# Expert slots with the tokens stationary and the up weights moving in two float32r parts

## The chip, the cores and the metric

The kernel runs on one core of one Trainium2 chip. Its time is the device time of one launch in microseconds, as the median of several executions. The engines named here are PE (TensorE, matrix products; PEld is its weight load), ACT (ScalarE), DVE (VectorE), POOL (GpSimd) and SP (SyncE, which only issues DMAs). A profile is one execution recorded by the hardware.

## The reference

The program is a chain of eight layers on 1354 tokens of 256 numbers: four graph attention layers and between them four feed-forward layers. The change concerns two of them, L1_ffn and L2_ffn. Both are mixtures of 8 experts: each token goes to its 2 best experts, and the two results are weighted and added to the token.

```python
# L1_ffn, for one token x and one chosen expert e (D = 256, F = 1024)
h = relu(x @ W1[e] + b1[e])            # 256 -> 1024
y = h @ W2[e] + b2[e]                  # 1024 -> 256
# L2_ffn (hidden 512): the up product has 2 * 512 columns, a gate half and an up half
g = x @ Wgu[e] + bgu[e]
y = (silu(g[:512]) * g[512:]) @ Wd[e] + bd[e]
# both: out = x_resid + gate0 * y(first expert) + gate1 * y(second expert)
```

## The kernel before

**Slots.** Each of the two layers sorts its 2 x 1354 (token, expert) pairs by expert into 29 slots (`SLOTS`) of 128 rows, each slot of one expert. A slot is one pass through the expert. The expert's number of a slot stands in a tile, and each engine loads it into a register before it reads that expert's weights (`expert(k)`). The weights of all 8 experts lie in SBUF in `expert_w`: the up weights (`up_w`, 1 MB an expert) and the down weights (`down`).

**One slot, before.** POOL gathers the slot's 128 token rows from DRAM into `slot_x` (L1637). PE turns them (`turn_x`, L1325) and ACT copies the result into `slot_xt` (L1398). ACT and DVE each copy one half of the expert's up weights to a fixed place, `slot_w` (L1406, L1558). PE then computes the hidden values directly turned, with inner rows on the partitions (`up`): 16 products of full float32, each with a 128x128 block of weights stationary and the 128 tokens moving (L1344), and two bias products of bf16 over 12 partitions (L1338). The chip runs each full float32 product as two instructions, so L1344 is 32 instructions a slot. ACT and DVE apply the activation and split the values: a float32r part (`ht_hi`) and the rest (`ht_lo`). The down product (`down_`) uses three float32r products for each 128 inner rows (L522 to L524, in the helper `product`), with the down weights split into `down_hi` (ACT, L1412) and `down_lo` (DVE, L1564); in L1_ffn the second half of the inner rows goes as four products of full float32 instead (L1361). DVE copies the result into `slot_y` (L1589) and POOL scatters it to DRAM (L1641).

**Overlap.** There are two buffers by parity for `slot_w`, `slot_xt`, the hidden PSUM banks and the `ht` tiles. PE's order for slot k is: up of k, turn of k+1, down of k-1 (`step`, L1365). Slots 3 to 26 run in hardware loops of two slots.

**The start of the layer.** SP issues in order: the router's weights, the biases (`spread_biases`), the normalised rows to DRAM (`store_rows`, waits for the normalisation), the rest of the up weights (none is left in L1_ffn, two experts in L2_ffn) and the 8 down weights. Meanwhile PE, ACT and DVE compute the routing and with it the slots' rows (`slot_hot`, L1528, to `target_row`, L1551). ACT and DVE start the slots once all weights have landed (`w_loaded`).

Of the kernel before, what the change touches and what calls it, by code (L numbers as in the profile page):

```python
# [24 lines left out]
ALU = mybir.AluOpType  # L25
# [33 lines left out]
def build(nc, d, out, stages=STAGES):  # L59

    with ExitStack() as ctx:
# [49 lines left out]
        first, second = choice[:, 0], choice[:, 1]  # L111
        gate = keep("gate", [P, TILES, 2])
# [129 lines left out]
        slot_silu = Area(shared_at + 4 * E * 3072)("slot_silu", [P, BANK])  # L242
        m5 = Area(m_at + 4 * 4 * D)
# [175 lines left out]
        class ms:  # L419
# [746 lines left out]
        def nibble_tensor(pe):  # L1166
# [6 lines left out]
            for t in range(TILES):  # L1173
# [16 lines left out]
                for x, kh in (("L1_ffn", 8), ("L2_ffn", 4))}  # L1190
# [4 lines left out]
        moe_counts = dict(w_loaded=16 * 2 * E, b_spread=16 * 5, item_ready=len(TURNS) + 1, item_hi=len(TURNS), logits=1, gap=1, gap_exp=1, chosen=1, counted=1, placed=1,  # L1195
                          rows_stored=16, hot_ready=2, mapped=1, sources_ready=1, x_turned=SLOTS,
                          w_kept_s=SLOTS, w_kept_v=SLOTS, xt_ready=SLOTS, h_ready=2 * SLOTS, silu_kept=0, h_hi=SLOTS,
                          h_lo=SLOTS, down_hi_kept=SLOTS, down_lo_kept=SLOTS, h_kept_v=SLOTS, y_ready=SLOTS, y_kept=SLOTS,
                          y_scaled=NG)
# [37 lines left out]
        def load_down(q, x, e):  # L1237
            q.dma_start(down[x][:, e], d[MOE[x][2]][e].rearrange("(k p) n -> p k n", p=P)).then_inc(ml[x].w_loaded, 16)  # L1238
# [6 lines left out]
        def spread_biases(q, x):  # L1245
            q.wait_ge(b_placed, 48 * len(moe_layers))
            s, scratch = ml[x], bias_scratch[moe_layers.index(x)]
            blocks = scratch[:, 0:E * 8, :].rearrange("i (e b) n -> i e b n", b=4)
            for b in range(4):
                q.dma_start(bias12[3 * b:3 * b + 3].rearrange("i e c n -> i (e c) n"), blocks[:, :, b, :]).then_inc(  # L1250
                    s.b_spread, 16)
            q.dma_start(bias3[:].rearrange("i e (b n) -> i (e b) n", n=P), scratch[:, E * 8:E * 10, :]).then_inc(
                s.b_spread, 16)
# [19 lines left out]
        def moe_tensor(pe, x, rows_base):  # L1273
# [39 lines left out]
            HB = 8 if x == "L1_ffn" else 4  # L1313
# [8 lines left out]
            def turn_x(k, parity, half):  # L1322
                pe.wait_ge(s.x_loaded[parity], (half + 1) * 16)
                for kb in range(KD):
                    ins = pe.transpose(psum[:, 6, kb * P:(kb + 1) * P], slot_x[:, parity, kb * P:(kb + 1) * P], ident[:])  # L1325
                ins.then_inc(s.x_turned, 1)

            def up(k, parity, early=False):

                e = expert(k)  # L1330
                pe.wait_ge(s.xt_ready, begun["xt_ready"] + k + 1)
                pe.wait_ge(s.w_kept_s, begun["w_kept_s"] + k + 1)
                pe.wait_ge(s.w_kept_v, begun["w_kept_v"] + k + 1)
                if not early:
                    pe.wait_ge(s.h_lo, begun["h_lo"] + k - 1)
                    pe.wait_ge(s.h_kept_v, begun["h_kept_v"] + k - 1)
                for c in range(2):
                    pe.matmul(psum[:, 2 * parity + c, :], one(bias12[:, e, c, :]),  # L1338
                              block_of[:].rearrange("p b n -> p (b n)"), start=True, stop=False)
                    for b in range(4):  # L1340
                        o = psum[:, 2 * parity + c, b * P:(b + 1) * P]
                        at = (4 * c + b) * P
                        for kb in range(KD):
                            ins = pe.matmul(o, slot_w[parity][:, kb, at:at + P], slot_xt[:, parity, kb, :],  # L1344
                                            start=False, stop=b == 3 and kb == KD - 1)
# [1057 lines left out]
```

## Time and profile before

| | |
|---|---|
| time, median of 3 executions (lowest, highest) | 1427.79 us (1426.98, 1431.98) |
| the profiled execution's own time | 1425.36 us |
| its span | 1423.6 us |
| PE busy | 1178.6 us (83%) |
| DVE busy | 796.1 us (56%) |
| ACT busy | 516.7 us (36%) |
| share of L1344 in the chain that ended last | 16% |

In rows of the trace, the first number is the start in us from the start of the span, the second the duration of the group; "x16" is a count; the brackets at the end give the idle time of the engine just before and what ended it. A matmul's duration holds its latency too: in a row of equal products the time of one is the distance between two starts. "PEclk" is the granted clock of TensorE, 1.00 for 2.4 GHz and 0.50 for 1.2 GHz.

### The profile page before, as it was taken

The page shows a single profiled execution, that of the slowest core. Times are in us where ns is not written, and L with a number is a line of the kernel's source. Part 1 is how long each engine was busy: PE and PEld are TensorE (multiplying, and loading weights), DVE is VectorE, ACT ScalarE, POOL GpSimd, SP SyncE. Part 2 cuts the span into 40 slices and gives each one's busy share as a digit, 9 for nine tenths or more (in the row PEclk, how much of TensorE's full clock was granted, in tenths as well). Part 3 has the DMA queues.
Part 4 walks back from the last instruction along what each step waited for, and adds up shares of the span by engine and source line. Part 5 has one row for each costly group of instructions (what it writes and reads, how often), then busy time and mean ns, then how long its engine had stood idle before and what let it go on. Part 6 is the DMA issues. An engine that isn't in the chain of part 4 may idle for free.

```text
span 1423.6 us, 22709 instructions
## 1 busy us (share of the span) xinstructions
PE 1178.6 (83%) x7822; PEld 1033.9 (73%) x7823; DVE 796.1 (56%) x1819; ACT 516.7 (36%) x847; POOL 310.0 (22%) x270
## 2 busy tenths in 40 slices
PE   4926999569999993588499999569998998687998
PEld 3913898458888882578388888458987897586886
DVE  6876566634444444798645555374545467565443
ACT  2403333223333332465145555343334343344210
POOL 2022233012322220000123333102330332242001
PEclk9956999779999996689699999879999999798999
DMA  3422450630010012460611111311201420213000
GB/s 118 154 84 77 157 198 32 194 108 30 33 33 30 29 28 87 163 240 12 224 34 41 41 37 41 93 77 59 79 12 75 163 79 12 93 47 94 23 26 30
DMA packets 57210, 113.46 MB, mean 80 GB/s; under 512 B 9587, under 2 KB 40085, under 8 KB 56369
## 3 DMA queue, kind: packets, MB, share of 16 engines
q1 hardware_dynamic: 49489, 92.72, 18.9%
q0 software_dynamic: 7648, 19.77, 4.3%
q8 instruction: 45, 0.74, 0.2%
q14 instruction: 28, 0.23, 0.1%
HBM read 94.16 MB, written 18.29 MB: 79 GB/s over the span
## 4 chain that ended last, share of the span: by engine, by line
PE 63%; DVE 13%; issue 12%; DMA 5%; POOL 3%; ACT 2%; SPq 2%; DVEq 0%; POOLq 0%; ACTq 0%
PE psum L1344 16%; PE psum L522 12%; PE psum L524 10%; PE psum L523 10%; PE psum L1361 3%; PE psum L648 3%; PE psum L1338 3%; DMA adj_rows<-in_adj 1%; SPq L1238 1%; DVE pt_lo L920 1%; DVE normed L545 1%; DVE stats L529 1%; PE psum L1325 1%; DVE probs L880 1%; DVE probs L866 1%
## 5 line engine op out<-in xcount | busy, mean ns | idle before, releaser
L1344 PE MATMUL psum<-slot_xt,slot_w 128*128 128x128 f32 x1856 | 241.6, 284 | 0.0
L1344 PEld LDWEIGHTS psum<-slot_xt,slot_w 128*128 128x128 f32 x1856 | 219.4, 194 | 26.9 <-issue 26.9
L767 ACT CAST pt_hi<-psum 128x512 fp32r<-128x512 f32 (+1 forms) x165 | 87.3, 552 | 220.4 <-PE psum L648 173.6
L1014 POOL TENSOR_TENSOR probs<-probs,adj_rows 128x1354 f32<-128x1354 f32 x33 | 96.1, 2911 | 269.3 <-ACT probs L757 269.3
L920 DVE TENSOR_TENSOR pt_lo<-psum,pt_hi 128x512 fp32r<-128x512 f32 x132 | 81.0, 639 | 126.0 <-ACT pt_hi L767 125.9
L522 PE MATMUL psum<-values_hi,pt_hi 128*128 128x256 f32 x484 | 141.1, 292 | 10.3 <-DVE pt_lo L920 10.3
L524 PE MATMUL psum<-values_hi,pt_lo 128*128 128x256 f32 x484 | 136.8, 283 | 0.0
L523 PE MATMUL psum<-values_lo,pt_hi 128*128 128x256 f32 x484 | 136.4, 282 | 0.0
L1641 POOL DMA_INDIRECT y_rows<-slot_y,target_row x58 | 57.3, 988 | 297.5 <-DVE slot_y L1589 297.5
L567 PE MATMUL psum<-ident,normed 128*128 128x128 f32 x154 | 32.2, 372 | 95.9 <-DVE normed L545 79.7
L1412 ACT CAST down_hi<-expert_w 128x1024 fp32r x58 | 60.6, 1045 | 114.9 <-PE psum L1361 94.3
L522 PEld LDWEIGHTS psum<-values_hi,pt_hi 128*128 128x128 f32 x484 | 91.8, 190 | 11.8 <-issue 11.6
L567 PEld LDWEIGHTS psum<-ident,normed 128*128 128x128 f32 x154 | 25.4, 196 | 101.2 <-issue 81.3
L1564 DVE TENSOR_TENSOR down_lo<-expert_w,down_hi 128x1024 fp32r<-128x1024 f32 x58 | 71.1, 1225 | 48.8 <-ACT down_hi L1412 48.8
L1637 POOL DMA_INDIRECT slot_x<-x_rows,source_row x58 | 75.5, 1302 | 92.0 <-DVE source_row L1549 55.3
L523 PEld LDWEIGHTS psum<-values_lo,pt_hi 128*128 128x128 f32 x484 | 92.0, 190 | 0.0
L524 PEld LDWEIGHTS psum<-values_hi,pt_lo 128*128 128x128 f32 x484 | 91.7, 189 | 0.0
L648 PE MATMUL psum<-ident,probs 128*128 128x128 f32 x484 | 68.5, 281 | 24.1 <-ACT probs L757 18.9
L1589 DVE COPY slot_y<-psum 128x256 f32<-128x256 f32 x58 | 24.6, 425 | 96.8 <-PE psum L1361 93.2
L648 PEld LDWEIGHTS psum<-ident,probs 128*128 128x128 f32 x484 | 56.2, 145 | 27.2 <-ACT probs L757 13.8
L757 ACT ACTIVATE probs<-probs,neg_max 128x1354 f32<-128x1354 f32 x44 | 63.0, 1431 | 26.1 <-DVE neg_max L907 25.1
L1406 ACT COPY slot_w<-expert_w 128x1024 f32 x58 | 60.2, 1041 | 33.3 <-DMA expert_w<-in_L_ffn_W 19.7
(389 smaller groups left out, 2880.1 us busy)
## 6 DMA issues: line engine op xcount, KB each, us to landing
adj_rows<-in_adj SPq DMA_DIRECT2D x50, 677.0 KB, 4.5
expert_w<-in_L_ffn_W SPq DMA_DIRECT2D x16, 1024.0 KB, 10.6
expert_w<-in_L_ffn_Wgu SPq DMA_DIRECT2D x8, 1024.0 KB, 9.5
gathered<-y_rows SPq DMA_DIRECT2D x8, 512.0 KB, 5.6
expert_w<-in_L_ffn_Wd SPq DMA_DIRECT2D x8, 512.0 KB, 9.8
routed_raw<-in_f_routed_out SPq DMA_DIRECT2D x4, 1024.0 KB, 9.1
x_rows<-normed SPq DMA_DIRECT2D x2, 1408.0 KB, 6.7
in_raw<-in_f_in SPq DMA_DIRECT2D x2, 1024.0 KB, 7.7
```

What stands on the lines that cost most here:

```text
L522: eng.matmul(o, lhs[0], rhs[0], start=start, stop=False)
L523: eng.matmul(o, lhs[0], rhs[1], start=False, stop=False)
L524: return eng.matmul(o, lhs[1], rhs[0], start=False, stop=stop)
L648: ins = pe.transpose(psum[:, turn_bank(x, n_), j * P:(j + 1) * P], probs[:, r % NPROB, cols], ident[:])
L757: a.activation(probs[:, r % NPROB, 0:N], probs[:, r % NPROB, 0:N], ACT.Exp, bias=neg_max[:, r:r + 1], accum_out=row_sum[:, r:r + 1]).then_ ...
L767: a.copy(pt_hi[:, n_ % NPT, 0:w_], src).then_inc(s.pt_hi_ready, 1)
L920: v.tensor_tensor(pt_lo[:, n_ % NPT, 0:w_ * P], psum[:, turn_bank(x, n_), 0:w_ * P], pt_hi[:, n_ % NPT, 0:w_ * P].bitcast(F32), ALU.subtra ...
L1014: ins = p.tensor_tensor(probs[:, r % NPROB, 0:N], probs[:, r % NPROB, 0:N], adj_rows[:, r % NADJ, :], ALU.mult)
L1344: ins = pe.matmul(o, slot_w[parity][:, kb, at:at + P], slot_xt[:, parity, kb, :], start=False, stop=b == 3 and kb == KD - 1)
L1412: a.copy(down_hi[:], down[x][:, e, 0:4, :].rearrange("p o b n -> p (o b) n")).then_inc(s.down_hi_kept, 1)
L1564: v.tensor_tensor(down_lo[:], down[x][:, e, 0:4, :].rearrange("p o b n -> p (o b) n"), down_hi[:].bitcast(F32), ALU.subtract).then_inc(s.d ...
L1637: p.indirect_dma_start(slot_x[:, parity, :], None, x_rows, bass.IndirectOffsetOnAxis(source_row[:, k:k + 1], 0)).then_inc(s.x_loaded[parit ...
```

## The change

For each slot of both layers:

- **Up product.** The turned tokens (`xt_hi`, `xt_lo`) are stationary now, and the expert's weights move, 512 columns at a time, split into two float32r parts (`w_up_hi` by ACT, `w_up_lo` by DVE). That is 12 products a slot of 512 moving columns each, in place of the 32 instructions of 128. The biases come after them: a selector of 24 rows (`sel_rows`) picks the expert's three bf16 parts out of `bias_rows24`.
- **Activation and turning back.** The hidden values now have the tokens on the partitions. They go to `slot_h`, and PE turns them back in blocks of 128x128 (`turn_h`): 8 a slot in L1_ffn, 4 in L2_ffn. ACT copies them out of PSUM (`ht_hi`, `ht_rest`).
- **Down product.** In L1_ffn as before. In L2_ffn the split of the down weights and of the hidden values is gone, and four products of full float32 (8 instructions) stand in place of 12 of float32r.
- **Buffers.** `w_up_hi`, `w_up_lo`, `xt_hi`, `xt_lo` and the hidden banks are single. ACT writes a half of the next slot's `w_up_hi` only when PE has finished that half of this slot.
- **Start of the layer.** ACT issues the row store, behind its copies of the turned rows; SP goes straight from the biases to the weights. The slots no longer wait for the down weights, only the first down product does. `slot_hot` now lies over `normed`, so DVE waits for the row store before L1528's instruction.

PE, one slot in the hardware loop of L2_ffn, before: from the wait for the weight and token copies (`up`) on.

```order
L1335 REGISTER_ALU [waits moe_w_kept_v,moe_w_kept_s,moe_xt_ready]
L1338 ISA [waits moe_h_kept_v,moe_h_lo]
L1338 MATMUL psum<-block_of,bias_160 128x512
L1344 MATMUL psum<-slot_xt,slot_w_174 128x128 x8
L1338 ISA
L1338 MATMUL psum<-block_of,bias_160 128x512
L1344 MATMUL psum<-slot_xt,slot_w_174 128x128 x8
L1323 ISA
```

The same place now: the wait is for the split tokens and weights.

```order
L1340 ISA [waits moe_xt_lo]
L525 MATMUL psum<-w_up_hi,xt_hi 128x512 [waits moe_w_lo]
L526 MATMUL psum<-w_up_lo,xt_hi 128x512
L527 MATMUL psum<-w_up_hi,xt_lo 128x512
L525 MATMUL psum<-w_up_hi,xt_hi 128x512
L526 MATMUL psum<-w_up_lo,xt_hi 128x512
L527 MATMUL psum<-w_up_hi,xt_lo 128x512
L1344 ISA
L1344 MATMUL psum<-bias_rows_162,sel_rows 128x512
```

The 16 products (32 instructions) of a slot became 12, the bias moved behind its six products, and the first product waits for DVE's last pieces (`xt_lo`, `w_lo`). At the end of a slot stand, new, the turns back:

```order
L1369 ISA
L1369 MATMUL psum<-bias_rows_162,sel_rows 128x256
L1349 REGISTER_ALU
L1351 MATMUL psum<-ident,slot_h 128x128 [waits moe_h_kept]
L1351 MATMUL psum<-ident,slot_h 128x128 x3
```

DVE, one slot in the hardware loop of L2_ffn, before: the down split, the weight copy for the next slot, the gate product, the split of the hidden values.

```order
L1564 ISA [waits moe_down_hi_kept]
L1564 TENSOR_TENSOR down_lo<-expert_w,down_hi 128x1024
L1555 ISA
L1555 TENSOR_LOAD slot_expert
L1555 ISA x2
L1557 ISA
L1558 ISA [waits moe_h_ready]
L1558 COPY slot_w_173<-expert_w 128x1024
L1572 ISA
L1574 REGISTER_ALU [waits moe_h_ready]
L1580 TENSOR_TENSOR ht_rest<-psum,slot_silu 128x512 [waits moe_silu_kept,moe_y_ready]
L1581 REGISTER_ALU
```

Now: half of the next slot's weights, the gate product, the other half, the tokens of the next slot.

```order
L1572 ISA
L1573 ISA [waits moe_w_hi]
L1573 TENSOR_TENSOR w_up_lo<-expert_w,w_up_hi 128x2x512
L1583 ISA [waits moe_silu_kept]
L1584 TENSOR_TENSOR slot_h<-psum,slot_silu 128x512 [waits moe_h_ready]
L1568 TENSOR_LOAD slot_expert
L1568 ISA x2
L1572 REGISTER_ALU
L1573 ISA [waits moe_w_hi]
L1573 TENSOR_TENSOR w_up_lo<-expert_w,w_up_hi 128x2x512
L1577 REGISTER_ALU
L1578 TENSOR_TENSOR xt_lo<-psum,xt_hi 128x256 [waits moe_xt_hi]
```

The gate product (into `slot_h`) stands between two pieces that PE waits for before it can begin the next slot, and the copy of `slot_y` comes behind them.

SP at the start of L1_ffn, before: biases, row store, down weights.

```order
L1250 DMA bias_160<-bias_scratch 3x16x128 [waits b_placed]
L1250 DMA bias_160<-bias_scratch 3x16x128 x3
L1252 DMA bias_161<-bias_scratch 3x2048
L1257 DMA x_rows<-normed 128x11x256 [waits rows_normed]
L1238 DMA expert_w<-in_L_ffn_W 128x8x256 x8
```

ACT at the start of L1_ffn, now: the row store stands behind the copies of the turned rows.

```order
L1400 COPY mturned<-psum 128x2x256 [waits moe_item_ready] x5
L1400 COPY mturned<-psum 128x2x128 [waits moe_item_ready]
L1262 DMA x_rows<-normed 128x11x256 [waits rows_normed]
L1403 ACT_TABLE_LOAD
L1403 ACTIVATE best<-best 128x11 [waits moe_gap]
```

On SP the row store is gone from between the biases and the weights.

```diff
-        slot_w = [m2("slot_w0", [P, KD, 1024]), Area(normed_at)("slot_w1", [P, KD, 1024])]
...
+        w_up_hi = m2("w_up_hi", [P, KD, 1024], F32R)
+        w_up_lo = m2("w_up_lo", [P, KD, 1024], F32R)
...
+            def up(k):
                 e = expert(k)
...
+                pe.wait_ge(s.xt_lo, begun["xt_lo"] + k + 1)
                 for c in range(2):
...
+                    cols = slice(c * BANK, (c + 1) * BANK)
+                    pe.wait_ge(s.w_lo, begun["w_lo"] + k * 2 + c + 1)
+                    for kb in range(KD):
+                        product(pe, psum[:, c, :], pairs(xt_hi, xt_lo)(slice(None), kb, slice(None)),
+                                pairs(w_up_hi, w_up_lo)(slice(None), kb, cols), kb == 0, False)
+                    pe.matmul(psum[:, c, :], one(sel_rows[:, e, :]), bias_rows24[:, cols], start=False, stop=True).then_inc(
+                        s.h_ready, 1)
+            def turn_h(k):
+                for c in range(NH_):
+                    pe.wait_ge(s.h_kept, begun["h_kept"] + k * NH_ + c + 1)
+                    for j in range(4):
+                        ins = pe.transpose(psum[:, 3 + c, j * P:(j + 1) * P], slot_h[:, (4 * c + j) * P:(4 * c + j + 1) * P],
+                                           ident[:])
+                    ins.then_inc(s.h_turned, 1)
+            def down_(k):
                 e = expert(k)
...
+                pe.wait_ge(s.ht_kept, begun["ht_kept"] + k + 1)
+                if split:
+                    pe.wait_ge(s.ht_lo, begun["ht_lo"] + k + 1)
+                    pe.wait_ge(s.down_lo, begun["down_lo"] + k + 1)
                 if not isinstance(k, int) or k > 0:
                     pe.wait_ge(s.y_kept, begun["y_kept"] + k)
...
+                o = psum[:, 5, 0:D]
+                for b in range(split):
+                    product(pe, o, pairs(ht_hi, ht_lo)(slice(None), slice(b * P, (b + 1) * P)),
+                            pairs(down_hi, down_lo)(slice(None), b, slice(None)), b == 0, False)
+                for b in range(split, HB):
+                    pe.matmul(o, ht_rest[:, (b - split) * P:(b - split + 1) * P], one(down[x][:, e, b, :]), start=b == 0, stop=False)
+                pe.matmul(o, one(sel_rows[:, e, :]), bias_rows24[:, 1024:1024 + D], start=False, stop=True).then_inc(s.y_ready, 1)
+            def step(k, parity, half, last=False):
+                up(k)
                 if not last:
                     turn_x(k + 1, 1 - parity, half + parity)
...
+                down_(k - 1)
+                turn_h(k)
...
+            store_rows(a, x, rows_at[x])
...
+            def up_hi(k, c, first=False):
+                cols, e = slice(c * BANK, (c + 1) * BANK), expert(k)
+                if not first:
+                    a.wait_ge(s.h_ready, begun["h_ready"] + k * 2 + c - 1)
+                a.copy(w_up_hi[:, :, cols], up_w[:, e, :, cols].rearrange("p o k n -> p (o k) n")).then_inc(s.w_hi, 1)
+            def keep_x(k):
                 a.wait_ge(s.x_turned, begun["x_turned"] + k + 1)
...
+                a.copy(xt_hi[:], psum[:, 2, 0:D].rearrange("p (k n) -> p k n", k=KD)).then_inc(s.xt_hi, 1)
+            def active(k, c):
+                a.wait_ge(s.h_ready, begun["h_ready"] + k * 2 + c + 1)
+                if x == "L1_ffn":
+                    a.activation(slot_h[:, c * BANK:(c + 1) * BANK], psum[:, c, :], ACT.Relu).then_inc(s.h_kept, 1)
+                else:
+                    a.activation(slot_silu[:], psum[:, 0, :], ACT.Silu).then_inc(s.silu_kept, 1)
...
+            def keep_h(k):
+                if split:
+                    a.wait_ge(s.h_turned, begun["h_turned"] + k * NH_ + 1)
+                    a.copy(ht_hi[:], psum[:, 3, :]).then_inc(s.ht_hi, 1)
+                a.wait_ge(s.h_turned, begun["h_turned"] + (k + 1) * NH_)
+                a.copy(ht_rest[:], psum[:, 2 + NH_, :]).then_inc(s.ht_kept, 1)
+            def step(k, first=False, last=False):
+                active(k, 0)
                 if not last:
...
+                    up_hi(k + 1, 0)
+                if NH_ == 2:
+                    active(k, 1)
                 if not last:
...
+                    up_hi(k + 1, 1)
+                    keep_x(k + 1)
+                if split:
+                    split_down(k, first)
+                keep_h(k)
...
+            v.wait_ge(s.rows_stored, begun["rows_stored"] + 16)
...
+            def up_lo(k, c):
+                cols, e = slice(c * BANK, (c + 1) * BANK), expert(k)
+                v.wait_ge(s.w_hi, begun["w_hi"] + k * 2 + c + 1)
+                v.tensor_tensor(w_up_lo[:, :, cols], up_w[:, e, :, cols].rearrange("p o k n -> p (o k) n"),
+                                w_up_hi[:, :, cols].bitcast(F32), ALU.subtract).then_inc(s.w_lo, 1)
+            def keep_x(k):
+                v.wait_ge(s.xt_hi, begun["xt_hi"] + k + 1)
+                v.tensor_tensor(xt_lo[:], psum[:, 2, 0:D].rearrange("p (k n) -> p k n", k=KD), xt_hi[:].bitcast(F32),
+                                ALU.subtract).then_inc(s.xt_lo, 1)
+            def gated(k):
+                v.wait_ge(s.silu_kept, begun["silu_kept"] + k + 1)
+                v.wait_ge(s.h_ready, begun["h_ready"] + k * 2 + 2)
+                v.tensor_tensor(slot_h[:, 0:BANK], psum[:, 1, :], slot_silu[:], ALU.mult).then_inc(s.h_kept, 1)
...
+            def step(k, parity, half, first=False, last=False):
                 if not last:
...
+                    up_lo(k + 1, 0)
+                if x == "L2_ffn":
+                    gated(k)
+                if not last:
+                    up_lo(k + 1, 1)
+                    keep_x(k + 1)
+                if not first:
+                    keep_y(k - 1, 1 - parity, half)
+                if split:
+                    split_down(k)
+                    keep_h(k)
...
-                    store_rows(sp, x, rows_at[x])
```

## Rows read from the trace of the kernel before

**Rows 1.** Stretches of 25 us: busy us of each engine (count), clock, DMA.
```profile
625.00:650.00 25.00, 20.68 (x173) 19.85 (x173) 24.76 (x41) 17.14 (x24) 0.00 (x0) 1.00 0.23 80
825.00:850.00 25.00, 25.00 (x184) 21.20 (x184) 14.15 (x20) 14.34 (x20) 9.09 (x8) 1.00 0.11 37
```
**Rows 2.** Timeline, DVE: copies of a slot's result, two of each layer.
```profile
313.53 0.42 DVE L1589 COPY slot_y<-psum 128x256 f32<-128x256 f32 x1 [3.09 <-PE psum L1361]
...
539.57 0.42 DVE L1589 COPY slot_y<-psum 128x256 f32<-128x256 f32 x1 [2.86 <-PE psum L1361]
...
906.54 0.42 DVE L1589 COPY slot_y<-psum 128x256 f32<-128x256 f32 x1
...
912.53 0.42 DVE L1589 COPY slot_y<-psum 128x256 f32<-128x256 f32 x1 [3.63 <-PE psum L524]
```
**Rows 3.** Timeline, PE: one slot of L2_ffn, from bias to the next bias.
```profile
853.32 0.39 PE L1338 MATMUL psum<-block_of,bias 12*128 12x512 bf16 x1
...
853.64 2.05 PE L1344 MATMUL psum<-slot_xt,slot_w 128*128 128x128 f32 x16
...
855.62 0.39 PE L1338 MATMUL psum<-block_of,bias 12*128 12x512 bf16 x1
...
857.82 0.38 PE L1325 MATMUL psum<-ident,slot_x 128*128 128x128 f32 x2
...
858.35 0.39 PE L522 MATMUL psum<-down_hi,ht_hi 128*128 128x256 f32 x1
...
859.97 0.39 PE L1338 MATMUL psum<-block_of,bias 12*128 12x512 bf16 x1
```
**Rows 4.** Timeline, PE: float32r products of 512 columns, full float32, turns.
```profile
154.00 0.39 PE L523 MATMUL psum<-q_lo,q_hi 128*128 128x512 f32 x1
154.23 0.39 PE L524 MATMUL psum<-q_hi,q_lo 128*128 128x512 f32 x1
...
470.82 1.89 PE L1361 MATMUL psum<-expert_w,ht_rest 128*128 x8
...
472.65 0.39 PE L1338 MATMUL psum<-block_of,bias 12*128 12x512 bf16 x1
...
628.67 1.42 PE L648 MATMUL psum<-ident,probs 128*128 128x128 f32 x11 [1.08 <-ACT probs L757]
```
**Rows 5.** Timeline, ACT and DVE: handing over in a slot.
```profile
304.54 0.37 ACT L1398 COPY slot_xt<-psum 128x256 f32<-128x256 f32 x1 [1.92 <-PE psum L1325]
305.19 1.04 ACT L1412 CAST down_hi<-expert_w 128x1024 fp32r x1 [0.28 <-issue]
...
853.52 1.04 ACT L1412 CAST down_hi<-expert_w 128x1024 fp32r x1 [0.80 <-PE psum L524]
...
854.72 1.23 DVE L1564 TENSOR_TENSOR down_lo<-expert_w,down_hi 128x1024 fp32r<-128x1024 f32 x1 [0.87 <-ACT down_hi L1412]
...
855.80 0.60 ACT L1423 ACTIVATE slot_silu<-psum 128x512 f32<-128x512 f32 x1 [0.29 <-PE psum L1344]
```
**Rows 6.** DMA issues of the page: count, KB each, us from issue to landing.
```profile
x_rows<-normed SPq DMA_DIRECT2D x2, 1408.0 KB, 6.7
```
**Rows 7.** Timeline, all engines: how the slots begin in L1_ffn and L2_ffn.
```profile
263.80 21.47 SPq L1238 DMA_DIRECT2D expert_w<-in_L_ffn_W  x8
...
267.54 0.37 ACT L1390 COPY mturned<-psum 128x256 f32<-128x256 f32 x1 [0.48 <-PE psum L567]
...
279.62 0.82 DVE L1528 TENSOR_TENSOR slot_hot<-place_slot,split_pos_b 128x638 bf16<-128x638 bf16 x1
...
294.43 0.66 PE L1325 MATMUL psum<-ident,slot_x 128*128 128x128 f32 x2 [8.55 <-DMA slot_x<-x_rows,source_row]
...
295.50 1.99 ACT L1406 COPY slot_w<-expert_w 128x1024 f32 x2 [19.72 <-DMA expert_w<-in_L_ffn_W]
...
297.90 0.60 PE L1338 MATMUL psum<-block_of,bias 12*128 12x512 bf16 x1 [2.81 <-ACT slot_xt L1398]
...
712.39 0.60 PE L1338 MATMUL psum<-block_of,bias 12*128 12x512 bf16 x1 [0.55 <-ACT slot_xt L1398]
```

More of the change, by code:

```diff
@@ L1194, in build @@
         TURNS = list(range(0, TILES, 2))
[L1195 to L1199, printed above, removed]
+        H_CHUNKS_OF = {"L1_ffn": 2, "L2_ffn": 1}
+        SPLIT_DOWN = {"L1_ffn": True, "L2_ffn": False}
+        moe_counts = dict(w_loaded=16 * E, down_loaded=16 * E, b_spread=16 * 6, sel_ready=1, item_ready=len(TURNS) + 1, item_hi=len(TURNS),
+                          logits=1, gap=1, gap_exp=1, chosen=1, counted=1, placed=1, rows_stored=16, hot_ready=2, mapped=1,
+                          sources_ready=1, x_turned=SLOTS, w_hi=2 * SLOTS, w_lo=2 * SLOTS, xt_hi=SLOTS,
+                          xt_lo=SLOTS, h_ready=2 * SLOTS, silu_kept=0, h_kept=2 * SLOTS, h_turned=2 * SLOTS, ht_hi=SLOTS,
+                          ht_lo=SLOTS, ht_kept=SLOTS, down_hi=SLOTS, down_lo=SLOTS, y_ready=SLOTS, y_kept=SLOTS, y_scaled=NG)
         for i, x in enumerate(moe_layers):
@@ L1324, in turn_x @@
                 for kb in range(KD):
-                    ins = pe.transpose(psum[:, 6, kb * P:(kb + 1) * P], slot_x[:, parity, kb * P:(kb + 1) * P], ident[:])
+                    ins = pe.transpose(psum[:, 2, kb * P:(kb + 1) * P], slot_x[:, parity, kb * P:(kb + 1) * P], ident[:])
                 ins.then_inc(s.x_turned, 1)
-            def up(k, parity, early=False):
+            def up(k):
                 e = expert(k)
[L1331 to L1336, printed above, removed]
-                for c in range(2):
[L1338 to L1345, printed above, removed]
-                    ins.then_inc(s.h_ready, 1)
@@ L1356, in down_ @@
-                pe.matmul(o, ones3[:], one(bias3[:, e, :]), start=True, stop=False)
-                for b in range(4):
-                    ins = product(pe, o, pairs(ht_hi, ht_lo)(slice(None), parity, slice(b * P, (b + 1) * P)),
-                                  pairs(down_hi, down_lo)(slice(None), b, slice(None)), False, b == HB - 1)
-                for b in range(4, HB):
-                    ins = pe.matmul(o, ht_rest[:, parity, (b - 4) * P:(b - 3) * P], one(down[x][:, e, b, :]),
-                                    start=False, stop=b == HB - 1)
@@ L1425, in keep_hi @@
-            def keep_hi(k, parity, early=False):
-                if x == "L2_ffn":
-                    a.wait_ge(s.h_kept_v, begun["h_kept_v"] + k + 1)
-                    if not early:
-                        a.wait_ge(s.y_ready, begun["y_ready"] + k - 1)
-                    a.copy(ht_hi[:, parity, :], ht_rest[:, parity, :]).then_inc(s.h_hi, 1)
-            def step(k, parity, early=False, last=False):
-                keep_down(k - 1, early=isinstance(k, int) and k == 1)
+            split, NH_ = SPLIT_DOWN[x], H_CHUNKS_OF[x]
@@ new lines, in active, with split_down @@
+            def active(k, c):
[4 more added lines that the diff above has]
+                    a.activation(slot_silu[:], psum[:, 0, :], ACT.Silu).then_inc(s.silu_kept, 1)
+            def split_down(k, first=False):
+                e = expert(k)
+                if first:
+                    a.wait_ge(s.down_loaded, begun["down_loaded"] + 16 * E)
+                else:
+                    a.wait_ge(s.y_ready, begun["y_ready"] + k)
+                a.copy(down_hi[:], down[x][:, e, 0:4, :].rearrange("p o b n -> p (o b) n")).then_inc(s.down_hi, 1)
```

213 lines of the change are left out of this document (79 added, 134 removed).

## Prediction

> **What bounds the kernel now.** I read the stretches of 25 us first. In the middle of both layers' slots PE is busy 25.00 of 25 us at clock 1.00 while DVE is busy 14.2 us and ACT 14.3 us (L2_ffn) [rows 1]: PE sets the pace. The copies of the slots' results give the pace: in L1_ffn 27 slots from 313.53 to 539.57, that is 8.37 us a slot; the last slot of L2_ffn ends 5.99 us behind the one before [rows 2]. One slot of L2_ffn on PE takes 6.65 us: up to the turn of the next tokens 4.50 us (two halves of 2.30 and 2.20 us, each with a bias product that holds PE 0.32 us), turn and down bias 0.53 us, twelve float32r products and the change of type 1.62 us [rows 3]. The 8 full float32 instructions of L1_ffn's down product take 1.83 us [rows 4]. The starts of the layers are bound otherwise: ACT waits 19.7 us for weights in L1_ffn, and PE's first turn waits for the gather [rows 7]. Outside the two layers nothing is touched.
>
> **PE's work for a slot.** Two neighbouring float32r products of 512 columns start 0.23 us apart; eleven turns in a row last 1.42 us, of which some 0.27 us is one's own latency, so 0.11 us each [rows 4]. A half of the new up is 6 x 0.23 = 1.37 us and a bias of 0.32 us, so 1.68 us, and up is 3.36 us plus 0.1 us for the change of type: 3.45 us in place of 4.50 us. Turning back costs 8 x 0.11 = 0.86 us in L1_ffn and 0.43 us in L2_ffn. The rest stays in L1_ffn (8.37 - 4.50 = 3.87 us). In L2_ffn the 1.62 us become 8 full float32 instructions, 1.83 us [rows 4], so 2.36 us with turn and bias. PE's sum is 3.45 + 3.87 + 0.86 = 8.18 us in L1_ffn; I take 8.15 us (bounds 7.9 and 8.4, by how many of the five changes of type cost 0.1 us). In L2_ffn it is 3.45 + 2.36 + 0.43 = 6.25 us. If PE stayed the bound, the layers would gain 0.2 and 0.4 us a slot.
>
> **The chain that the single buffers make.** The next slot's up weights can be split only after this slot's half is done, and PE needs all of them and the split tokens before it goes on. From PE's first up product of slot k, with the handing-over times of rows 5:
> - first half and bias done, ACT starts: 1.37 + 0.21 (bias streaming) + 0.15 = 1.73 us (ACT's silu starts 0.18 us behind the start of the product that follows its half: 855.80 against 855.62 [rows 3, 5]).
> - activation, then the load of the expert's number: 0.65 us (304.54 to 305.19). At 2.38.
> - `w_up_hi`, first half, the same 1024 elements as L1412: 1.04 us. At 3.42. DVE 0.16 us behind (853.52 + 1.04 = 854.56, 854.72). At 3.58.
> - `w_up_lo`, first half: 1.23 us, the next instruction 1.14 us behind its start. At 4.72.
> - L2_ffn only: gate product, with the register load behind it 0.65 us. At 5.37.
> - `w_up_lo`, second half: 1.14 us (its `w_up_hi` is done at 4.4). At 6.51.
> - `xt_lo`, 128x256 from PSUM like L1589: 0.42 us [rows 2]. At 6.93. PE some 0.25 us behind. At 7.18.
>
> So L2_ffn is no longer bound by PE (6.25) but by this chain: 7.18 us a slot, 0.53 us more than before. Bounds: 6.9 us if each hand-over costs 0.05 us, 7.4 us if each costs 0.2 us. What waits behind it: nothing but the next slot's up on PE; `slot_y` comes behind the chain on DVE and the scatter behind that, both with most of a slot to spare. In L1_ffn there is no gate product, but ACT has the second activation between its two halves: the second `w_up_hi` ends at 5.02, `w_up_lo` starts at 5.18, `xt_lo` ends at 6.74, PE could start at 7.0, and it is busy until 8.15. The new work of ACT (two activations, two `w_up_hi`, `xt_hi`, `down_hi`, two copies of turned values, 5.7 us) and of DVE (5.2 us) hides there behind PE; `ht_lo` is ready at about 10.3 us, and the down product that needs it starts at 8.15 + 3.8 = 12.0 us. This cover is 1.2 us wide for the up and 1.7 us for the down. The adds of POOL (selector instead of `block_of`) lie before the routing is done and cost nothing.
>
> **Start and end of the layers.** L1_ffn: the slots no longer wait for the down weights, and these start earlier: SP issues them behind the biases instead of at 263.80 [rows 7], some 3.5 us. The gather that PE waited for until 294.43 came through a full DMA system; with the weights done near 292 I put its landing just behind, at 292.4. Then `xt_hi` and `xt_lo` (0.70 + 0.37 + 0.04 + 0.42 + 0.25 us, the first from the low clock) let up begin at 294.2 in place of 297.90: -3.7 us. L2_ffn: its gather was late by nothing, so the split of the tokens and a slightly late store (below) make it +1.5 us against 712.39. The first slot then waits for the chain at the low clock: +0.5 and +0.15 us. At the end, the last slot of L1_ffn has the turned copies behind the down split: +0.3 us. In L2_ffn there is no split to wait for: 0.5 + 0.2 + 0.6 + 0.2 for turn and copy, 1.8 for the products, so 3.3 in place of 5.99 us [rows 2]: -2.7 us.
>
> **The row store.** This is the cost that the trace doesn't show: the store now waits for ACT's last copy (267.54, so issued near 268.0) and competes with the down weights, and DVE waits for it before `slot_hot` (279.62) [rows 7]. Before, it stood ahead of the weights and landed 6.7 us behind its issue [rows 6]. Alone that would be 274.7, with 4.9 us to spare: the lower bound is nothing. If it gets half of the traffic, its 1.4 MB need as much time again: store and weights, 9.8 MB, took from 263.4 to 295.4, so 1.4 MB are some 4.6 us, and it lands at 279.3; I take 1 us of delay in each layer, since this is nearest to a tie. The upper bound is that it lands with the last weights, near 292: 12 us in L1_ffn, of which the gather, free of them then, gives 3 back, and about 5 us in L2_ffn.
> The Trainium skill (DMA: Bandwidth & Descriptors, section "Queues, rings and completion order") says that each DMA engine takes turns between the queues with work, a whole packet at a time, and that SP and ACT have a queue each. By that rule the store gets its half, and the sum is as I have it; the gather of 128 rows, which PE awaited 8.6 us [rows 7], would speak for the later landing. No row shows the two hardware queues side by side.
>
> **The sum.** L1_ffn: -3.7 (start) + 0.5 - 27 x 0.23 = -6.2 + 0.3 = -9.1 us. L2_ffn: +1.5 + 0.15 + 27 x 0.53 = 14.3 - 2.7 = +13.3 us. Together +4.2 us. On the profiled execution's own 1425.36 us that makes 1429.6 us; the median of the runs shown stands 2.43 us above it, so 1432 us. With the bounds of the slots, L1_ffn moves by -6.8 and +6.8 us, L2_ffn by -7.6 and +5.9 us. A change of less than 0.5% (7 us) can't be told from none here.
>
> **Rivals.**
> - *Both layers keep to PE.* If ACT and DVE hand over faster than in rows 5, or PE's queue hides the wait, L2_ffn runs at 6.25 us: 27 x -0.40 = -10.8 in place of +14.3 us, and the total is 1432 - 25 = 1407 us. For it: PE is the bound everywhere in these stretches now. Against it: it needs 0.93 us out of a chain in which busy time alone (1.58 + 0.60 + 1.04 + 1.14 + 0.62 + 1.14 + 0.42 = 6.54 us) exceeds 6.25. A half-way case, L2_ffn at 6.8 and L1_ffn at 7.95, gives 1432 - 10 - 5 = 1417 us. 0.13 for both.
> - *The store is late.* It decides from the moment at which it lands behind 279.62. With the upper bound in both layers less what I have counted: 1432 + 8 + 4 = 1444 us. For it: the weights fill the DMA engines, and the gather was slow. Against: a queue of its own. 0.22.
> - *The clock falls in L2_ffn*, where PE now waits 0.9 us in each 7.2 us. Each slot would then run its 6.25 us at half speed, in all 27 x 3 to 5 us: 1513 us and more. Against it: from 625 to 650 PE is busy only 20.68 of 25 us and its clock is 1.00 [rows 1], with waits of 1.08 us before each group of turns [rows 4]. 0.03.
> - *The parts don't move at the price of float32r.* Then up would cost twice as much, and both layers lose over 2 us a slot, 1550 us. Against it: the same kind of product, with the same helper, runs at 0.23 us [rows 4]. 0.01.
>
> **How the numbers follow.** The forecast has 0.61. Within it the time lies in 1423 to 1441 us, a third of it above 1435. Faster by over 0.5% (under 1420.7) takes 0.13 of the first rival and 0.06 of the forecast: 0.19. Slower by over 0.5% (above 1434.9) takes 0.20 of the forecast, 0.2 of the store and 0.04 of the last two: 0.43. Within: 0.38. The range of 8 in 10 reaches from the half-way case to the late store: 1418 to 1446 us.
>
> **What would show it.** PE's up of a slot at 3.4 us with 0.23 us between products; in L1_ffn PE busy throughout and 8.15 us between copies of `slot_y`; in L2_ffn an idle time of 0.9 us a slot before the first up product, released by DVE's `xt_lo`, and 7.2 us between the copies; clock 1.00 in both; no wait, or one of about 1 us, of DVE before `slot_hot`; L1_ffn's first up near 294. Wrong it would be if that wait is long, if PE has no idle time in L2_ffn, or if it has some in L1_ffn, where a longer chain would take 27 x its excess over 8.15 us.

## The result, and the profile after

The changed kernel takes 1449.98 us (median of 4 executions, 1444.01 to 1453.0); beside it the kernel before took 1427.97 us. The ratio is 1.0144 (95% interval 1.0102 to 1.0185): 22 us slower, where the prediction had 4 us slower and a range that ended at 1446 us. The profiled execution took 1447.62 us with a span of 1445.9 us, PE busy 1184.9 us (82%), DVE 838.6 us (58%), ACT 591.6 us (41%).

Stretches of both layers' slots, changed kernel (bounds and length of the stretch, then busy us of PE, PEld, DVE, ACT, POOL with counts, then the granted clock, DMA share, GB/s):

```profile
400.00:450.00 50.00, 50.00 (x271) 37.23 (x270) 30.21 (x36) 33.20 (x49) 13.56 (x13) 1.00 0.10 31
825.00:850.00 25.00, 22.87 (x101) 15.11 (x101) 13.11 (x18) 12.14 (x18) 5.89 (x6) 1.00 0.10 33
```

PE is busy throughout in L1_ffn, but no longer in L2_ffn; before, it was busy 25.00 of 25 us there [rows 1]. The clock is 1.00 (2.4 GHz) in both.

The copies of the slots' results on DVE, changed kernel, first and last but one of L1_ffn, then first, last but one and last of L2_ffn:

```profile
314.99 0.42 DVE L1600 COPY slot_y<-psum 128x256 f32<-128x256 f32 x1 [0.33 <-PE psum L1369]
...
541.25 0.43 DVE L1600 COPY slot_y<-psum 128x256 f32<-128x256 f32 x1 [5.08 <-PE psum L1369]
...
731.37 0.41 DVE L1600 COPY slot_y<-psum 128x256 f32<-128x256 f32 x1
...
931.87 0.42 DVE L1600 COPY slot_y<-psum 128x256 f32<-128x256 f32 x1 [1.37 <-PE psum L1369]
...
935.44 0.42 DVE L1600 COPY slot_y<-psum 128x256 f32<-128x256 f32 x1 [3.14 <-PE psum L1369]
```

Against [rows 2]: 27 slots of L1_ffn take 226.26 us (226.04 before), 8.38 us each. 27 slots of L2_ffn take 200.50 us; before, from 727.14 to 906.54, it was 179.40 us. That is 7.43 us a slot in place of 6.64 us, and 21.1 of the 22.3 us between the two profiles' spans. The first of these copies in L2_ffn, kernel before:

```profile
727.14 0.43 DVE L1589 COPY slot_y<-psum 128x256 f32<-128x256 f32 x1
```

One slot of L1_ffn on PE, changed kernel (start, duration, instruction):

```profile
458.30 0.47 PE L525 MATMUL psum<-w_up_hi,xt_hi 128*128 128x512 f32 x1
458.62 0.40 PE L526 MATMUL psum<-w_up_lo,xt_hi 128*128 128x512 f32 x1
458.85 0.40 PE L527 MATMUL psum<-w_up_hi,xt_lo 128*128 128x512 f32 x1
...
459.54 0.40 PE L527 MATMUL psum<-w_up_hi,xt_lo 128*128 128x512 f32 x1
459.87 0.39 PE L1344 MATMUL psum<-bias_rows,sel_rows 24*128 24x512 bf16 x1
460.18 0.50 PE L525 MATMUL psum<-w_up_hi,xt_hi 128*128 128x512 f32 x1
460.52 0.39 PE L526 MATMUL psum<-w_up_lo,xt_hi 128*128 128x512 f32 x1
...
462.09 0.44 PE L1331 MATMUL psum<-ident,slot_x 128*128 128x128 f32 x2
...
465.84 1.09 PE L1351 MATMUL psum<-ident,slot_h 128*128 128x128 f32 x8
466.69 0.47 PE L525 MATMUL psum<-w_up_hi,xt_hi 128*128 128x512 f32 x1
```

Between products the distance is 0.23 us, as forecast. But the last one before a bias holds 0.33 us, the bias 0.31 us and the first one behind it 0.34 us. The first product of the slot, behind the full float32 turns (L1351), holds 0.32 us. A half takes 1.90 us and the whole up 3.79 us (458.30 to 462.09), not 3.45 us.

One slot of L2_ffn on PE, ACT and DVE, changed kernel, the chain that the prediction set up:

```profile
828.74 0.49 PE L525 MATMUL psum<-w_up_hi,xt_hi 128*128 128x512 f32 x1 [0.73 <-DVE xt_lo L1578]
...
830.75 0.60 ACT L1426 ACTIVATE slot_silu<-psum 128x512 f32<-128x512 f32 x1 [2.12 <-PE psum L1344]
...
831.60 2.20 ACT L1414 CAST w_up_hi<-expert_w 128x1024 fp32r x2 [0.25 <-issue]
...
832.79 1.23 DVE L1573 TENSOR_TENSOR w_up_lo<-expert_w,w_up_hi 128x1024 fp32r<-128x1024 f32 x1 [3.85 <-ACT w_up_hi L1414]
...
833.93 0.68 DVE L1584 TENSOR_TENSOR slot_h<-psum,slot_silu 128x512 f32<-128x512 f32 x1
834.53 1.21 DVE L1573 TENSOR_TENSOR w_up_lo<-expert_w,w_up_hi 128x1024 fp32r<-128x1024 f32 x1
...
835.66 0.42 DVE L1578 TENSOR_TENSOR xt_lo<-psum,xt_hi 128x256 fp32r<-128x256 f32 x1
...
836.22 0.49 PE L525 MATMUL psum<-w_up_hi,xt_hi 128*128 128x512 f32 x1 [0.70 <-DVE xt_lo L1578]
```

The chain runs as forecast and PE waits 0.70 us at its end, released by `xt_lo`. It is 7.48 us long here. Silu starts 2.01 us behind PE's first product (forecast 1.73), `w_up_hi` 0.85 us behind Silu (forecast 0.65); the rest, from `w_up_hi` to PE's next first product, is 4.62 us in place of 4.80 us.

The routing of both layers, DVE, changed kernel: the first instruction that needs the router's sums, and `slot_hot`, which waits for the row store.

```profile
275.84 0.25 DVE L1489 TENSOR_TENSOR router_sb<-psum,router_b 128x88 f32<-128x88 f32 x1 [11.76 <-PE psum L1286]
...
283.96 0.82 DVE L1540 TENSOR_TENSOR slot_hot<-place_slot,split_pos_b 128x638 bf16<-128x638 bf16 x1
...
702.53 0.82 DVE L1540 TENSOR_TENSOR slot_hot<-place_slot,split_pos_b 128x638 bf16<-128x638 bf16 x1 [1.30 <-DMA x_rows<-normed]
```

The store takes 12.6 us from issue to landing (median of two), against 6.7 [rows 6], and costs 1.30 us in L2_ffn.

### The profile page after: what moved, and what is told of

Read it like the earlier page. It is cut to its first block, busy times and chain, and to the rows that moved or that the text cites. A ratio compares the mean times of both kernels' runs of the same rounds, so it can differ in the third digit from the quotient of the medians.

```text
span 1445.9 us, 21090 instructions
## 1 busy us (share of the span) xinstructions
PE 1184.9 (82%) x6894; PEld 977.9 (68%) x6895; DVE 838.6 (58%) x1848; ACT 591.6 (41%) x963; POOL 295.5 (20%) x266
## 4 chain that ended last, share of the span: by engine, by line
PE 59%; DVE 14%; issue 13%; DMA 5%; ACT 4%; POOL 3%; DVEq 2%; SPq 0%; POOLq 0%; ACTq 0%
PE psum L525 15%; PE psum L527 13%; PE psum L526 13%; PE psum L1368 3%; PE psum L651 3%; PE psum L1344 3%; ACT w_up_hi L1414 2%; PE psum L1351 2%; DMA adj_rows<-in_adj 1%; DVE pt_lo L923 1%; DVE w_up_lo L1573 1%; PE psum L570 1%; DVE stats L532 1%; DMA x_rows<-normed 1%; DVE probs L883 1%
## 5 line engine op out<-in xcount | busy, mean ns | idle before, releaser
L1573 DVE TENSOR_TENSOR w_up_lo<-expert_w,w_up_hi 128x1024 fp32r<-128x1024 f32 x116 | 141.7, 1223 | 179.4 <-ACT w_up_hi L1414 179.4
L1414 ACT CAST w_up_hi<-expert_w 128x1024 fp32r x116 | 121.3, 1047 | 43.8 <-DVE target_row L1563 26.6
L525 PE MATMUL psum<-w_up_hi,xt_hi 128*128 128x512 f32 x232 | 104.5, 450 | 23.8 <-DVE xt_lo L1578 23.8
L1368 PE MATMUL psum<-expert_w,ht_rest 128*128 x464 | 111.6, 384 | 0.8 <-ACT ht_rest L1441 0.8
L526 PE MATMUL psum<-w_up_lo,xt_hi 128*128 128x512 f32 x232 | 92.9, 400 | 0.0
L527 PE MATMUL psum<-w_up_hi,xt_lo 128*128 128x512 f32 x232 | 92.9, 400 | 0.0
L1368 PEld LDWEIGHTS psum<-expert_w,ht_rest 128*128 128x128 f32 x464 | 84.9, 192 | 10.6 <-issue 1.2
L1653 POOL DMA_INDIRECT slot_x<-x_rows,source_row x58 | 65.6, 1132 | 93.4 <-DVE source_row L1561 62.7
L525 PEld LDWEIGHTS psum<-w_up_hi,xt_hi 128*128 128x128 f32 x232 | 44.4, 191 | 50.5 <-DVE w_up_lo L1573 22.8
## 6 DMA issues: line engine op xcount, KB each, us to landing
x_rows<-normed ACTq DMA_DIRECT2D x2, 1408.0 KB, 12.6
```

Of the source, the lines that this page charges most:

```text
L525: eng.matmul(o, lhs[0], rhs[0], start=start, stop=False)
L526: eng.matmul(o, lhs[0], rhs[1], start=False, stop=False)
L527: return eng.matmul(o, lhs[1], rhs[0], start=False, stop=stop)
L1368: pe.matmul(o, ht_rest[:, (b - split) * P:(b - split + 1) * P], one(down[x][:, e, b, :]), start=b == 0, stop=False)
L1414: a.copy(w_up_hi[:, :, cols], up_w[:, e, :, cols].rearrange("p o k n -> p (o k) n")).then_inc(s.w_hi, 1)
L1573: v.tensor_tensor(w_up_lo[:, :, cols], up_w[:, e, :, cols].rearrange("p o k n -> p (o k) n"), w_up_hi[:, :, cols].bitcast(F32), ALU.subtra ...
```

## Experiments

Each edit is to the changed kernel. "Slot" is the mean over 25 slots between copies of `slot_y`.

**Biases first.** The products keep their order; only the biases move ahead of them.

```diff
+                for c in range(2):
+                    pe.matmul(psum[:, c, :], one(sel_rows[:, e, :]), bias_rows24[:, c * BANK:(c + 1) * BANK], start=True, stop=False)
                 pe.wait_ge(s.xt_lo, begun["xt_lo"] + k + 1)
...
-                    pe.matmul(psum[:, c, :], one(sel_rows[:, e, :]), bias_rows24[:, cols], start=False, stop=True).then_inc(
-                        s.h_ready, 1)
```

> The changed kernel with the two bias products of a slot's up step issued first, before the wait for xt_lo, and the twelve split products behind them. Theory A (each change of operand type on TensorE, f32r to bf16 and back, costs some 0.1 us beside the products' own 0.23 and the bias's 0.31): L1 slot 8.38 -> about 8.2 us (one pair of changes fewer), L2 slot 7.48 -> about 7.1 (both biases lie in the 0.7 us in which TensorE waited for xt_lo anyway, and the first half ends 0.4 earlier on the chain), profile 1447.6 -> about 1431. Rival B (no price of a type change, the 0.1 us belong to the end and start of a bank): L1 stays at 8.38, L2 gains the bias's own 0.31 alone, 7.17, profile about 1439. Rival C (L2 is not bound by the chain through the first half's end): L2 stays at 7.48 and the time at 1442 to 1448.

Measured: L1_ffn 8.11 us a slot, L2_ffn 7.21 us, 1433.25 us (ratio to the kernel before 1.0037, 1.0016 to 1.0057). PE in L1_ffn:

```profile
452.69 0.60 PE L1338 MATMUL psum<-bias_rows,sel_rows 24*128 24x512 bf16 x2
453.22 0.51 PE L525 MATMUL psum<-w_up_hi,xt_hi 128*128 128x512 f32 x1
453.56 0.40 PE L526 MATMUL psum<-w_up_lo,xt_hi 128*128 128x512 f32 x1
...
455.88 0.39 PE L527 MATMUL psum<-w_up_hi,xt_lo 128*128 128x512 f32 x1
456.11 0.38 PE L1331 MATMUL psum<-ident,slot_x 128*128 128x128 f32 x2
```

Twelve products stand in one row now, none between the two halves costs more than 0.23 us, and the step from a float32r product to a turn (0.23 us) is free. Up is 3.42 us, 0.37 us less; the eight turns ahead of it now hold PE 1.03 us instead of 0.85 us, so the slot gains 0.27 us. The bank rival is excluded: the end of one half and the start of the next cost nothing. That is theory A in L1_ffn. In L2_ffn the gain of 0.21 us is less than A's 0.4: Silu starts 1.69 us behind the first product instead of 2.01, but the biases don't hide. They come behind the turns back, whose wait for the gate product is new (0.37 to 0.50 us), and behind 0.2 to 0.6 us in which PE waits for nothing that the profile shows; they end as `xt_lo` does, or later. PE loads the expert's number in that place; that this load fills the time is not shown.

**Up biases left out.**

```diff
-                    pe.matmul(psum[:, c, :], one(sel_rows[:, e, :]), bias_rows24[:, cols], start=False, stop=True).then_inc(
-                        s.h_ready, 1)
...
+                    ins.then_inc(s.h_ready, 1)
```

> The changed kernel with the up step's bias products left out in both layers (the first layer's and gate's biases are not added). Theory A (type changes cost 0.1 us each): the up step of L1 falls from 3.79 to about 2.86 us, L1 slot 8.38 -> 7.45, L2 slot 7.48 -> 7.06 (chain 0.42 shorter), profile 1447.6 - 25 - 11 = about 1411. Rival B (a bias product costs its own 0.31 us and nothing beside): L1 slot 7.75, L2 slot 7.17, profile about 1422.

Measured: 7.39 and 7.01 us, 1408.48 us. The two bias products cost 0.99 us a slot of L1_ffn, 0.50 each, where one's own distance is 0.31: theory A. PE in L1_ffn:

```profile
462.59 0.49 PE L525 MATMUL psum<-w_up_hi,xt_hi 128*128 128x512 f32 x1
462.91 0.40 PE L526 MATMUL psum<-w_up_lo,xt_hi 128*128 128x512 f32 x1
...
465.46 0.38 PE L1331 MATMUL psum<-ident,slot_x 128*128 128x128 f32 x2
```

Up is 2.87 us. The 0.32 us of the first product stay without any bias: they come from the full float32 turns before it.

**A fixed selector row.**

```diff
-                    pe.matmul(psum[:, c, :], one(sel_rows[:, e, :]), bias_rows24[:, cols], start=False, stop=True).then_inc(
+                    pe.matmul(psum[:, c, :], one(sel_rows[:, 0:1, :]), bias_rows24[:, cols], start=False, stop=True).then_inc(
```

> The changed kernel whose up-bias products take a fixed row of the selector (expert 0's bias for every slot) instead of the one that a register names. Theory A (the 0.1 us before and behind the bias products are the change of operand type): up step 3.79 and L1 slot 8.38 us, unchanged. Rival B (they come from the register in the address of the stationary operand): up step about 3.5, L1 slot 8.1 us, time 8 us less.

Measured: 8.40 and 7.42 us, the last product before a bias still holds 0.33 us; 1453.34 us. Theory A. The register in the address costs nothing. What no run takes apart: a bias product differs from its neighbours in its type and also in its rows (24 partitions in place of 128). In favour of the type: the first product behind the turns, with 128 partitions on both sides, costs 0.09 us more as well.

**One register load a slot.**

```diff
-            def up_hi(k, c, first=False):
-                cols, e = slice(c * BANK, (c + 1) * BANK), expert(k)
+            def up_hi(k, c, e, first=False):
+                cols = slice(c * BANK, (c + 1) * BANK)
...
             def step(k, first=False, last=False):
+                if not last:
+                    e = expert(k + 1)
                 active(k, 0)
                 if not last:
-                    up_hi(k + 1, 0)
+                    up_hi(k + 1, 0, e)
```

and the same in DVE's `step`.

> The changed kernel with the expert's number loaded into a register once a slot on ScalarE and on VectorE, ahead of the wait for the first half, instead of once before each half's weight copy. Theory A (the load stands on L2's chain: 0.25 us of issue between Silu and w_up_hi, 0.1 between the two w_up_hi copies): L2 slot 7.48 -> 7.2 to 7.3, profile about 1441; L1 as it is, TensorE-bound at 8.38. Rival B (0.25 us is what follows an activation anyway): no change, 1447.

Measured: L2_ffn 7.07 us a slot, L1_ffn 8.38 us, 1436.67 us (1.0054, 1.0029 to 1.0078). ACT:

```profile
827.94 0.60 ACT L1426 ACTIVATE slot_silu<-psum 128x512 f32<-128x512 f32 x1 [1.73 <-PE psum L1344]
...
828.43 1.04 ACT L1414 CAST w_up_hi<-expert_w 128x1024 fp32r x1
```

From Silu to `w_up_hi` it is 0.49 us in place of 0.85 us; all of the gain a slot (0.36) is this one load: every other step of the chain is the same within 0.01 us. That holds for the step behind the gate product too, 0.60 us with DVE's load in it and without. Theory A, and more than it expected.

**A second pair of split up weights in L2_ffn,** in the quarter of `expert_w` that L2_ffn's smaller down weights leave free.

```diff
+        spare = Area(shared_at + 4 * E * (UP + 4 * D))
+        HI = [w_up_hi, spare("w_up_hi2", [P, KD, 1024], F32R)]
+        LO = [w_up_lo, spare("w_up_lo2", [P, KD, 1024], F32R)]
...
-                    a.wait_ge(s.h_ready, begun["h_ready"] + k * 2 + c - 1)
+                    a.wait_ge(s.h_ready, begun["h_ready"] + k * 2 + c + 1 - 2 * SETS[x])
```

ACT prepares both halves ahead of its Silu, DVE both ahead of its gate product.

> The changed kernel with a second pair of tiles for the split up weights in L2_ffn (every other slot uses it), so that ScalarE and VectorE prepare slot k+1 while slot k's products run; L1_ffn as in the changed kernel. Theory A (L2 is bound by the chain through the single pair of tiles: half's end, Silu, w_up_hi, w_up_lo, gate, w_up_lo, xt_lo): TensorE's idle 0.7 us in front of a slot goes, L2 slot 7.48 -> 6.84 us (its busy time), 27 x 0.64 = 17 us less, profile about 1430, which is still 0.2 us a slot above the kernel before. Rival B (ScalarE and VectorE slow each other or TensorE down, or the turned tokens bind): L2 slot at least 7.2 us, profile 1440 or more.

Measured: L2_ffn 6.57 us a slot, L1_ffn 8.40 us, 1422.79 us (0.9957, 0.9934 to 0.998). PE is busy throughout:

```profile
825.00:850.00 25.00, 25.00 (x110) 16.56 (x108) 14.45 (x19) 13.41 (x20) 7.56 (x8) 1.00 0.13 42
```

Theory A. The slot is 0.27 us shorter than it expected: a busy time counts the latency at the end of a row of products. By distances between starts one slot is up 3.77, turn 0.27, down 1.83, bias 0.21 and turns back 0.41 us, 6.5 us in all. With this alone the change is 0.4% faster than the kernel before (5 us; the interval reaches from 0.2% to 0.7%).

**The row store back on SP.**

```diff
-            store_rows(a, x, rows_at[x])
...
                     spread_biases(sp, x)
+                    store_rows(sp, x, rows_at[x])
```

> The changed kernel with the row store issued by the SP queue between the biases and the expert weights, as in the kernel before. Theory A (on ScalarE's queue the store shares the transfer engines with the weights that SP has already issued, and lands 12 to 13 us after its issue instead of 7): it lands 6 to 8 us after its issue, VectorE's wait in front of slot_hot (1.3 us in L2, 0.3 to 0.5 in L1) goes, L2's start is 1.3 us shorter, the slots stay at 8.38 and 7.42 us, profile 1.5 to 2 us less. Rival B (the weights, issued later, now bind the start of the slots): ScalarE waits for w_loaded and nothing is gained.

Measured: the store lands 6.7 us behind its issue, DVE doesn't wait before `slot_hot` in either layer, ACT doesn't wait for weights, and the slots are 8.40 and 7.42 us; 1451.91 us (1.0147, 1.0123 to 1.0171). The wait went, as theory A says, and L2_ffn's first up product comes 35.96 us behind the last attention product instead of 37.15. But its first `slot_y` comes 53.41 us behind, in the first profile 53.00, and no total of this kernel shows 1.3 us.

**The changed kernel again.**

> The changed kernel once more. Theory A (the 3.2 us that its first profile lost between the last attention product and the router's sum belong to that execution's clock and not to the kernel): a second execution can show 15.9 us for this stretch instead of 19.1, with the slots at 8.38 and 7.42 us again, 1444 to 1450. Rival B (the kernel's own order, the weights issued 1.6 us earlier, makes it): 19.1 us again.

Measured: 1449.12 us (1.0115, 1.0089 to 1.014); slots 8.40 and 7.42 us. From the last attention product to `router_sb` it is 15.88 us in this profile, 19.07 us in the first; the kernel before had 15.89 us. Theory A. The router's products on PE, first profile and this one:

```profile
267.05 1.71 PE L1286 MATMUL psum<-router_raw,mturned 128*128 128x8 f32 x8
```

```profile
270.35 0.96 PE L1286 MATMUL psum<-router_raw,mturned 128*128 128x8 f32 x8
```

Eight take 1.71 us at the lower clock, 0.96 us at the higher. In this profile it was L2_ffn's routing that took longer (DVE sat idle 10.57 us before `router_sb`, 7.63 in the first), so the total is no lower. Of the twelve profiles of this document four show 18.8 to 19.1 us for the stretch in L1_ffn, and eight, the kernel before among them, 15.9 to 16.0 us.

**All three, and L2_ffn's down product split as well.**

> The changed kernel with the three edits together: bias products first, one register load a slot, a second pair of split up weight tiles in L2. If L1 is bound by TensorE and by the type changes alone: L1 slot 8.11 as with the biases first. If L2 with two pairs is bound by TensorE: the slot falls by the same type changes from 6.57 to 6.3 us. Time 1422.8 (two pairs alone) - 7 - 7 = about 1409. Rival: in L2 ScalarE or VectorE now binds (their busy time is 3.7 and 4.6 us a slot) or the turned tokens do, and the slot stays at 6.5 or more: about 1416.

Measured: 8.11 and 6.30 us a slot, 1407.29 us (0.9835, 0.9799 to 0.9871), as expected.

> The three edits together, and L2's down product split into twelve f32r products of 256 columns (as the kernel before had it) instead of four f32 products in two parts each. TensorE: 12 x 0.12 = 1.44 us plus the spacings at the type changes instead of 1.83, so L2 slot 0.2 to 0.3 us below the three edits without it, 27 x 0.25 = 7 us: about 1402. Rival: VectorE, whose work a slot rises from 4.6 to some 5.9 us, or its chain ht_hi, ht_lo before down, holds TensorE up: no gain or a loss of up to 5 us.

Measured: 8.11 and 6.37 us, 1408.37 us (0.9862, 0.9835 to 0.989): no gain. PE has 1.5 us of idle time in 25 (0.2 us with the three edits alone), and the busy time of DVE rises from 14.58 to 20.98 us. Most of PE's idle time lies in every second slot, ahead of the biases:

```profile
825.68 0.69 DVE L1602 TENSOR_TENSOR slot_h<-psum,slot_silu 128x512 f32<-128x512 f32 x1
...
826.42 0.66 PE L1358 MATMUL psum<-ident,slot_h 128*128 128x128 f32 x4
...
827.66 0.60 PE L1344 MATMUL psum<-bias_rows,sel_rows 24*128 24x512 bf16 x2 [0.58 <-issue]
```

The turns begin as DVE's gate product ends (825.68 + 0.69), and the 0.58 us come behind them. That fits the rival, but the profile names no wait for DVE in front of the biases, and no run settles it.

**The same, and the row store on SP.**

> As the run with the split down product, and the row store back on the SP queue. Expected 1.5 to 2 us less than without it (the waits of 0.4 and 1.3 us in front of slot_hot), about 1400; rival: no difference.

Measured: 1410.57 us (0.9856, 0.9833 to 0.9878), slots 8.11 and 6.37 us: no difference, the rival.

The version with three edits beats both kernels: it is 22 us under the one before.

## Why the prediction was wrong

| step, us | forecast | measured in the first profile |
|---|---|---|
| L1_ffn, start | -3.2 | +0.3 |
| L1_ffn, 27 slots | -6.2 | +0.2 |
| L1_ffn, last slot | +0.3 | +0.4 |
| L2_ffn, start | +1.7 | +2.2 |
| L2_ffn, 27 slots | +14.3 | +21.1 |
| L2_ffn, last slot | -2.7 | -2.4 |
| the other layers | 0 | +0.5 |
| sum | +4.2 | +22.3 |

L1_ffn's start is taken from the last attention product to the first `slot_y`, L2_ffn's from the last `slot_y` of L1_ffn to its own first. The rows of the starts hold for this execution only: from the last attention product to L2_ffn's first `slot_y` it is 53.00 us here, 57.43 us in the second profile and 50.64 us before. Of the 18.1 us between forecast and measurement the slots make 13.2 us, and L1_ffn's start 3.5 us.

- **The mechanism stood.** L1_ffn stays bound by PE, L2_ffn turns from PE to the chain through the single pair of tiles, and a second pair takes it back to PE (shown).
- **PE's up product, "3.36 us plus 0.1 us for the change of type: 3.45 us", failed.** It measured 3.79 us. The sum priced one change of type where there are four, 0.1 us each: behind the turns, ahead of each bias and behind the first one. The forecast had taken a bias at 0.32 us from rows in which it stood beside other kinds of product. In L1_ffn this is more than the whole missing gain: up is 0.34 us too long, the rest of the slot 0.14 us shorter than forecast (4.59 for 4.73 us), the sum of 8.18 us had been taken as 8.15, and the slot takes 8.38 for 8.15 us; the upper bound of 8.4 held it. In L2_ffn it sits in "first half and bias done", 2.01 for 1.73 us: two of the four changes lie there, and the bias holds PE 0.31 us where that step counted 0.21.
- **"Activation, then the load of the expert's number: 0.65 us" failed.** It measured 0.85 us, of which 0.36 is the load. The price came from a copy of 256 columns (304.54 to 305.19) that lasts 0.37 us, and an activation of 512 columns stands in its place, which lasts 0.60 us, as the forecast's own row at 855.80 has it. The idle time between the two was right (0.28 and 0.25 us). Together with the point before that is +0.48 us, less 0.18 us in the other steps: 7.48 us in this slot, and 7.40 to 7.49 us in 26 of the 27 distances, at or beyond the bound of 7.4. The last distance is 6.20 us, which makes the mean 7.43.
- **The start of L1_ffn was right but for the clock.** The first profile lost 3.2 us in the routing, where PE ran at the lower clock, and the second did not: there the stretch from the last attention product to the first `slot_y` is 54.89 us, before it was 57.92, so 3.0 us less, with 3.2 forecast. In part this is luck, for the two terms miss in opposite directions: the first up product came 4.5 us earlier (forecast 3.7), and the first slot took 1.4 us more (forecast 0.5). Why the clock falls earlier in one execution than in another, no run settles; profiles with the same routing code show both.
- **The store** took 12.1 us in L1_ffn, where the forecast shared the transfer engines between two queues and got 11.3 us. It was just in time in the first profile and 0.3 to 0.8 us late in eight others; in L2_ffn it was 0.7 to 1.9 us late in all nine. The Trainium skill (DMA: Bandwidth & Descriptors, section "Queues, rings and completion order") has each DMA engine alternate between its queues. The trace agrees: beside the weights on SP's queue the store takes 12.1 and 13.2 us, ahead of them on SP's own queue 6.7 us.
- **The rivals** "both layers keep to PE", "the clock falls in L2_ffn" and "the parts don't move at the price of float32r" did not happen; clock 1.00 and 0.23 us exclude the last two. The rival "the store is late" named 1444 us, close to what was measured, but its cause was not at work: the store cost nothing in L1_ffn and 1.30 us in L2_ffn.

Left open: the 0.5 us of the other layers, and the spread of single executions of one kernel, 9 to 10 us for the changed one and 18 us for the one with three edits.

## What to carry to other kernels

A chain with one buffer a stage is worth summing step by step before choosing single buffers: here a slot whose PE work fell to 6.57 us ran at 7.43 us, and 16 KB a partition that lay free bought all of it back. Price each change of operand type at the place where it will stand, count them, and put the odd products together. Take the price of a step from a row of the same instruction and size. A register load goes ahead of the wait, not between two instructions of the chain.

## What the runs showed of the hardware

- TensorE at 2.4 GHz: going from a float32r product to a bf16 one of 24 partitions, and back, costs 0.1 us each (0.33 and 0.34 us in place of 0.23); from float32 turns to a float32r product it costs 0.09 us (0.32), from a float32r product to a float32 turn nothing (0.23).
- A load of a register from SBUF ahead of an instruction with a dynamic address: 0.36 us on ScalarE between Silu and its next copy.
- A 1.4 MB store lands 12 to 14 us after its issue on ScalarE's queue beside 1 MB weight loads on SP's, and 6.7 us after it when it is issued ahead of them on SP's.
